# Subject product moved beside the scores, four tokens per register load, setup spread, longer warming

**Profile.** One profiled execution on the slowest core, in us unless ns is written; L12 is line 12 of the kernel. 1 busy time (PEld: TensorE's weight loads), 2 busy tenths in 40 slices (PEclk: granted clock), 3 DMA queues, 4 the chain that ended last, 5 costly groups with the idle time before them and its releaser, 6 DMA issues.

```text
span 221.2 us, 5234 instructions
## 1 busy us (share of the span) xinstructions
PE 210.7 (95%) x1341; PEld 183.7 (83%) x1341; DVE 141.7 (64%) x494; ACT 126.8 (57%) x321; POOL 57.7 (26%) x94
## 2 busy tenths in 40 slices
PE   5979999999999999999999999999999999999944
PEld 1569888998899889998899889988899899987823
DVE  1716864886649763886658763886558672846383
ACT  2547654667556755667456755667457753556231
POOL 3404402332142302341242302341232302140020
PEclk9999999999999999999999999999999999999995
DMA  5799994603049801796049801894059401231101
GB/s 141 244 366 391 345 269 168 236 4 47 1 133 339 239 9 47 243 361 59 0 152 373 174 13 47 263 349 53 31 165 366 53 0 60 86 39 9 52 0 47
DMA packets 18065, 33.06 MB, mean 149 GB/s; under 512 B 2938, under 2 KB 3714, under 8 KB 18050
## 3 DMA queue, kind: packets, MB, share of 16 engines
q1 hardware_dynamic: 15856, 28.65, 36.2%
q0 software_dynamic: 2048, 4.20, 12.4%
q10 hardware_dynamic: 146, 0.03, 0.1%
HBM read 30.78 MB, written 2.10 MB: 149 GB/s over the span
## 4 chain that ended last, share of the span: by engine, by line
PE 94%; DVE 3%; issue 1%; ACT 1%; POOL 0%; ACTq 0%; DVEq 0%; POOLq 0%
PE hb L857 14%; PE ab L907 13%; PE ab L916 7%; PE ab L915 7%; PE ab L914 7%; PE hb L893 7%; PE hb L894 7%; PE hb L892 7%; PE kb L951 3%; PE kb L938 3%; PE fb L851 3%; PE fb L840 3%; PE kb L926 2%; PE kb L944 1%; PE fb L833 1%; PE ab L797 1%
## 5 line engine op out<-in xcount | busy, mean ns | idle before, releaser
L633 DVE SCALAR_TENSOR_TENSOR h_lo<-hb,h_hi 128x512 fp32r<-128x512 f32 x64 | 43.2, 687 | 20.8 <-ACT h_hi L422 20.1
L422 ACT ACTIVATE h_hi<-hb 128x512 fp32r<-128x512 f32 x64 | 36.9, 600 | 13.1 <-PE hb L894 11.8
L907 PEld LDWEIGHTS ab<-h_sel,wo_in 128*128 128x128 f32 x256 | 32.8, 191 | 2.1
L857 PE MATMUL hb<-x2t,wi_in 128*128 128x128 f32 x256 | 33.5, 280 | 0.3 <-DVE x2t L627 0.3
L907 PE MATMUL ab<-h_sel,wo_in 128*128 128x128 f32 x256 | 33.7, 275 | 0.0
L857 PEld LDWEIGHTS hb<-x2t,wi_in 128*128 128x128 f32 x256 | 31.0, 192 | 1.2 <-issue 0.5
L892 PE MATMUL hb<-x2h,swi_h 128*128 128x512 f32 x64 | 29.0, 453 | 0.0
L346 POOL TENSOR_TENSOR x2l<-x2t,x2h 128x512 fp32r<-128x512 f32 x8 | 10.5, 1314 | 70.3 <-ACT x2h L415 70.3
L914 PE MATMUL ab<-h_hi,swo_h 128*128 128x512 f32 x64 | 26.5, 415 | 0.0
L916 PE MATMUL ab<-h_lo,swo_h 128*128 128x512 f32 x64 | 25.4, 397 | 0.0
L915 PE MATMUL ab<-h_hi,swo_l 128*128 128x512 f32 x64 | 25.3, 396 | 0.0
(11 more groups left out here) (171 smaller groups left out, 360.8 us busy)
## 6 DMA issues: line engine op xcount, KB each, us to landing
wi_in<-in_wi SPq DMA_DIRECT2D x32, 256.0 KB, 4.2
wo_in<-in_wo SPq DMA_DIRECT2D x32, 256.0 KB, 5.4
x_in<-in_x SPq DMA_DIRECT2D x8, 256.0 KB, 5.9
wsub<-in_subj_wt POOLq DMA_DIRECT2D x32, 64.0 KB, 3.5
kt<-in_sidet SPq DMA_DIRECT2D x8, 256.0 KB, 5.6
side_in<-in_side SPq DMA_DIRECT2D x8, 256.0 KB, 5.8
emb_in<-in_embed POOLq DMA_DIRECT2D x32, 64.0 KB, 3.4
xt_in<-in_xt SPq DMA_DIRECT2D x7, 256.0 KB, 5.7
```

The costliest lines, as they stand in the source:

```text
L422: nc.scalar.activation(dst, flat(hb[c % NH]), ACT.Relu).then_inc(h_sb, 1)
L633: nc.vector.scalar_tensor_tensor(out=h_lo[c % NH][:], in0=flat(hb[c % NH]), scalar=0.0, in1=h_hi[c % NH][:].bitcast(F32), op0=ALU.max, op1 ...
L857: m = nc.tensor.matmul(hb[k % NH][:, b, :], wi_in[g.p][:, b, k * 128:(k + 1) * 128], x2t[g.p][:, b, :], start=True, stop=True)
L907: m = nc.tensor.matmul(acc[:, b, :], wo_in[g.p][:, b, k, :], h_sel[c % NH][:, b, :], start=k == 0 and b == 0, stop=k == FC - 1, skip_group ...
```

**Timings so far.**

- time, median of 3: 222.66 us (222.33 to 222.75)
- time of the profiled execution: 222.93 us
- its span: 221.2 us
- TensorE busy in the span: 210.7 us (95%)
- VectorE, ScalarE, GpSimd busy: 141.7, 126.8, 57.7 us
- moved by DMA: 33.06 MB, mean 149 GB/s

**Computes.**

```python
def _L0_cond_ref(hidden, W1, b1, v, prompt_type_ids):
    scores = jnp.einsum('bsa,a->bs', jnp.tanh(jnp.einsum('bsd,da->bsa', hidden, W1) + b1), v)
    # mask: prefix, postfix or all but itself, by prompt type
    masked_scores = jnp.where(mask, scores[:, None, :], NEG_INF)
    p = jax.nn.softmax(masked_scores, axis=-1)
    cnt = jnp.sum(mask, axis=-1).astype(hidden.dtype)
    return jnp.einsum('bjl,bld->bjd', p, hidden) / cnt[..., None]

def _L1_cond_ref(x, subject_id, weight, bias):
    return jnp.einsum('bnh,boh->bno', x, weight[subject_id]) + bias[subject_id][:, None, :]

x = x + _L0_cond_ref(x, L0_cond_W1, L0_cond_b1, L0_cond_v, itok_B_0_2)
x = x + _L1_cond_ref(x, itok_B_0_7, L1_cond_weight, L1_cond_bias)
x = x + _L2_cond_ref(...)   # one selected and two shared experts of width 512, gated by token 0
x = x + _L3_cond_ref(...)   # attention over a side input, query shifted by a stage's embedding
```

**Modification.**

- The subject product is made from x^T and the weights (x W^T, tokens in partitions) in `subject`, x is added on VectorE (`subject_sum`), and `pooled` multiplies P + I with the sum. `copy_x1` is gone, and `add_bias` is one operation on the whole group in place of four.
- Four tokens are loaded into registers by one instruction instead of four.
- `zeros`, `ident` and `ones` are set on VectorE instead of GpSimd; v_first has a load of its own; tokens are compared as integers without a conversion first.
- At the start TensorE makes 6 warming products instead of 5, and the 2 later ones are gone; loads of group 1 are issued later.
- In the steps `scores2`, `max2`, `exp2`, `norm2`, `pn_turn`, `copy_pnt` and `pooled` move by a chunk.

```diff
-        def picks(eng, g, row, entries, samples=ALL):
-            return [eng.value_load(toks[0:1, row, bass.ds(g.n * GS + b, 1)], min_val=0, max_val=entries - 1)
-                    for b in range(samples.start, samples.stop)]
+        def picks(engine, g, row, entries):
+            _, values = nc.values_load_multi_w_load_instructions(
+                toks[0:1, row, bass.ds(g.n * GS, GS)], engines=(engine,), min_val=0, max_val=entries - 1)
+            return values
...
+        def subject_bank(g, samples=ALL):
+            if g.first:
+                return hb[samples.start * 2 // GS]
+            return front_bank(g)
...
-                kinds = picks(sp, g, 0, NEXP)
+                kinds = picks(mybir.EngineType.SP, g, 0, NEXP)
...
                 if g.first:
+                    sp.dma_start(bias_rows[:], subj_b).then_inc(ld_bias, 16)
+                    load_xt(fixed(1))
                     load_shared_in()
...
-                load_xt(fixed(1))
                 load_x(g)
-                sp.dma_start(bias_rows[:], subj_b).then_inc(ld_bias, 16)
                 sp.wait_ge(ld_tok, 16)
                 load_mid(g)
+                sp.dma_start(swo_in[:].rearrange("f e c d -> f (e c d)"), swo).then_inc(ld_swo, 16)
                 load_x(fixed(1))
-                sp.dma_start(swo_in[:].rearrange("f e c d -> f (e c d)"), swo).then_inc(ld_swo, 16)
                 sp.dma_start(gate_sb[:], gate_w).then_inc(ld_gate, 16)
...
-            nc.gpsimd.memset(zeros[:], 0.0).then_inc(pool_set, 1)
-            nc.gpsimd.memset(ident[:], 0.0).then_inc(pool_set, 1)
+            nc.gpsimd.memset(side_of[:], 2.0).then_inc(pool_set, 1)
             nc.gpsimd.iota(row_i[:], pattern=[[0, 1]], base=0, channel_multiplier=1).then_inc(pool_set, 1)
-            nc.gpsimd.memset(ones[:], 1.0).then_inc(pool_set, 1)
-            nc.gpsimd.memset(side_of[:], 2.0).then_inc(pool_set, 1)
-            pool.wait_ge(pool_set, 5)
-            nc.gpsimd.affine_select(out=ident[:], in_=ident[:], compare_op=ALU.not_equal, fill=1.0, base=0,
-                                    pattern=[[-1, 128]], channel_multiplier=1).then_inc(ident_set, 1)
+            pool.wait_ge(pool_set, 2)
...
+            def identity():
+                pool.wait_ge(set_dve, 2)
+                nc.gpsimd.affine_select(out=ident[:], in_=ident[:], compare_op=ALU.not_equal, fill=1.0, base=0,
+                                        pattern=[[-1, 128]], channel_multiplier=1).then_inc(ident_set, 1)
...
                 load_wsub(g)
+                identity()
+
+                pool.wait_ge(ld_wi[g.p], 16 * GS)
+                load_wsub(fixed(1))
                 split_x2(g)
-                load_wsub(fixed(1))
...
-            def copy_x1(g, samples=ALL):
-                act.wait_ge(x1_ps, GS * g.n + samples.stop)
-                nc.scalar.copy(x1t[:, samples, :], front_bank(g, samples)[:, samples, :]
-                               ).then_inc(x1_sb, count(samples))
...
+                act.dma_start(v_first[:], v_rows).then_inc(ld_v, 16)
+                act.wait_ge(set_dve, 3)
...
+                copy_pnt(g, early)
+                copy_pnt(g, late)
                 tanh(h)
-                copy_pnt(g, early)
-                copy_x1(g, early)
-                copy_pnt(g, late)
-                copy_x1(g, late)
...
-                    if c == 8 and gf is not None:
-                        copy_pnt(gf)
...
-                            copy_x1(gf)
+                            copy_pnt(gf)
                     if gb_ is not None:
                         if c == 1:
                             gate(gb_)
-                        if c == 7:
+                        if c == 8:
...
+                nc.vector.memset(zeros[:], 0.0).then_inc(set_dve, 1)
+                nc.vector.memset(ident[:], 0.0).then_inc(set_dve, 1)
+                nc.vector.memset(ones[:], 1.0).then_inc(set_dve, 1)
...
-                for b in range(samples.start, samples.stop):
-                    nc.vector.scalar_tensor_tensor(out=x2t[g.p][:, b, :], in0=front_bank(g, samples)[:, b, :],
-                                                   scalar=bias[:, bass.ds(g.n * GS + b, 1)], in1=x1t[:, b, :],
-                                                   op0=ALU.add, op1=ALU.add).then_inc(x2_sb, 1)
+                nc.vector.tensor_tensor(x2t[g.p][:, samples, :], front_bank(g, samples)[:, samples, :],
+                                        bias[:, bass.ds(g.n * GS + samples.start, count(samples))]
+                                        .rearrange("p (b o) -> p b o", o=1).to_broadcast([128, count(samples), S]),
+                                        ALU.add).then_inc(x2_sb, count(samples))
+
+            def subject_sum(g, samples=ALL):
+
+                dve.wait_ge(y_ps, GS * g.n + samples.stop)
+                dve.wait_ge(ld_x[g.p], 16 * (g.turn + 1))
+                nc.vector.tensor_tensor(y[:, samples, :], subject_bank(g, samples)[:, samples, :],
+                                        x_in[g.p][:, samples, :], ALU.add).then_inc(y_sb, count(samples))
...
-                tokens_to_float()
+                kinds()
                 make_masks(g)
+                max1(g, early)
                 counts()
-                max1(g, early)
-                subject_onehot()
                 max1(g, late)
                 norm1(g, early)
+                subject_onehot()
+                subject_sum(g, early)
                 norm1(g, late)
                 copy_bias()
+                dve.wait_ge(bias_set, 1)
+                subject_sum(g, late)
                 add_bias(g, early)
                 add_bias(g, late)
...
-                    if c == 6 and gb_ is not None:
+                    if c == 6 and gf is not None:
+                        subject_sum(gf)
+                    if c == 7 and gb_ is not None:
                         max2(gb_)
-                    if c == 8 and gb_ is not None:
+                    if c == 9 and gb_ is not None:
...
+                if not g.first:
+
+                    pe.wait_ge(y_sb, GS * (g.n + 1))
...
-            def pooled(g, samples=ALL):
-                pe.wait_ge(pnt_sb, GS * g.n + samples.stop)
-                pe.wait_ge(ld_x[g.p], 16 * (g.turn + 1))
-                for b in range(samples.start, samples.stop):
-                    m = nc.tensor.matmul(front_bank(g, samples)[:, b, :], x_in[g.p][:, b, :], pnt[:, b, :],
-                                         start=True, stop=True)
-                m.then_inc(x1_ps, count(samples))
-
             def subject(g, samples=ALL):
-                pe.wait_ge(x1_sb, GS * g.n + samples.stop)
                 if g.first:
                     pe.wait_ge(ld_wsub0[samples.start * 2 // GS], 16 * GS // 2)
                 else:
                     pe.wait_ge(ld_wsub[g.p], 16 * GS * (g.turn + g.p))
+
+                    pe.wait_ge(nmax1_sb, GS * (g.n + 1))
                 for b in range(samples.start, samples.stop):
-                    m = nc.tensor.matmul(front_bank(g, samples)[:, b, :], wsub[g.p][:, b, :], x1t[:, b, :],
+                    m = nc.tensor.matmul(subject_bank(g, samples)[:, b, :], xt_in[g.p][:, b, :], wsub[g.p][:, b, :],
+                                         start=True, stop=True)
+                m.then_inc(y_ps, count(samples))
+
+            def pooled(g, samples=ALL):
+                pe.wait_ge(pnt_sb, GS * g.n + samples.stop)
+                pe.wait_ge(y_sb, GS * g.n + samples.stop)
+                for b in range(samples.start, samples.stop):
+                    m = nc.tensor.matmul(front_bank(g, samples)[:, b, :], y[:, b, :], pnt[:, b, :],
                                          start=True, stop=True)
                 m.then_inc(x2_ps, count(samples))
...
             def front(g):
                 h = fixed(1)
-                pe.wait_ge(pool_set, 1)
-                warm(5)
+                pe.wait_ge(set_dve, 1)
+                warm(6)
                 pe.wait_ge(ld_pack, 16)
                 early, late = HALVES
                 z(g, early)
                 z(g, late)
+                pe.wait_ge(ld_v, 16)
                 scores1(g, early)
                 scores1(g, late)
+                subject(g, early)
+                subject(g, late)
                 z(h)
-                biases()
-                warm(2)
                 pe.wait_ge(ident_set, 1)
                 pn_turn(g, early)
+                biases()
+                pn_turn(g, late)
                 pooled(g, early)
-                pn_turn(g, late)
-                subject(g, early)
                 pooled(g, late)
-                hid_ahead(g, (0, 1), early)
-                subject(g, late)
-                hid_ahead(g, (2, 3), early)
-                hid_ahead(g, (0, 1, 2, 3), late)
+                hid_ahead(g, early)
+                hid_ahead(g, late)
...
-                        if c == 6:
+                        if c == 7:
                             scores2(gb_)
                         if c == 11:
```

(79 more changed lines are left out.)

**Effect.** Slower: a run takes 3.1% more time than it did.

The kernel became slower: 229.26 us median (228.82 to 230.34) against 222.5 us (222.32 to 222.75), a ratio of 1.031 with a 95% interval of 1.0272 to 1.0349. The profiled execution took 230.34 us, the slowest of four; its span is 228.7 us. One execution of a later run, 231.13 us at a lower granted clock than the others, is left out of that run's median.

A forecast was written before the change was run, and what follows sets the result against it. TensorE bounds the steady part, so only the first 18 us gain: 1.2 + 0.45 + 0.55 + about 1.2 less 1.4 for subject products and their wait, 2.0 us; predicted 220.7 us, from 219.4 to 222.6.

The forecast's parts named there:

- The loop and the end should be worth 0.: Steady steps and tail: TensorE bounds them with as many products of the same shape as before, so 0 us gained.
- The start was forecast 2.0 us shorter: First 18 us, where TensorE waits in a chain: gains of 1.2, 0.45, 0.55 and about 1.2 us, less 1.4 us.
- x W^T + x leaves the chain from the probabilities to the hidden products: Start, group 0: copy of x1t (0.38 us) and early subject product (about 0.73 us) leave the chain, 1.2 us with gaps.
- with weights from about 9.5 us on: Start: subject weights of group 0, issued about 1.3 us earlier, were to be there from about 9.5 us.
- the 1.4 us allowed for the subject products and their wait: Start: loss of 1.4 us as subject products (1.2 us, more at half speed) stand before z of group 1.
- The earlier issue of the weights: Start: one register load for four brings the weights' issue, at 6.09 us before, forward by about 1.3 us.
- The rival: Start: new waits keep TensorE slow until the hidden products, costing about 3.8 us more; ends near 224.4 us; slower 0.10.

**Why the prediction was wrong.**

It forecast 220.7 us; 229.26 us was measured. The main cause is one line of the schedule: the scores, maximum, exponentials and normalization of the side attention were moved one chunk later, and the transpose that needs their result was left where it was. With these four calls alone put back, the changed kernel took 224.66 us, 4.6 us less; moved alone in the kernel before, they made it 6.1 us slower (228.49 us), of which the profile shows 4.9 us in the loop and 0.7 us in the tail. The other 2.3 us came from the start, where TensorE waits for loads and then works at half its clock.

- **"The loop and the end should be worth 0." This step failed, and it was the dearest.** The argument counted TensorE's products and found as many as before. It did not ask how far apart a producer and a consumer stand. Before, the normalized probabilities were ready 0.9 us ahead of the transpose. The shift put the exponentials behind the relu of chunk 8 and the normalization behind the h_lo of chunk 9, so each of the six steps took 25.25 us instead of 24.68 us, and the last one 0.97 us more: 4.4 us together. Idle time of ScalarE and VectorE did not help, since what counted was the order of their queues.
- **The start was forecast 2.0 us shorter and was 3.05 us longer in the profile.** That x W^T + x leaves the chain from the probabilities to the hidden products was right. The failed step is "with weights from about 9.5 us on", and with it the 1.4 us allowed for the subject products and their wait. The first pair was there at 8.62 us, the second only at 12.65 us, since one of the four loads took 6.4 us to land. From the end of the scores to z of group 1 it was 5.8 us. With only the side attention put back, the second pair was there at 10.91 us in the profile and that stretch was 3.5 us: still more than 1.4 us.
- **The earlier issue of the weights was right in size, in part by luck.** It was forecast 1.3 us earlier, from one register load in place of four, and came 1.6 us earlier. But at the start the wait in front of the issue fell only from 2.88 us to 2.34 us; about 1.1 us came from the setup that had left GpSimd, which the prediction did not name.
- **The rival named the right mechanism at the start and had its size wrong.** It said that new waits, for weights or for xt of group 1, could keep TensorE slow, until the hidden products ran at half speed. Both loads were late: with the wait for the late weights taken out, TensorE waited for xt instead, z of group 1 ran at half speed again, and the kernel was not clearly faster (227.81 us, ratio 1.0242, 1.0138 to 1.0346). But the hidden products took 3.81 us, full speed; what ran at half speed was the work ahead of them. With the idle stretch filled by 14 warming products that work took 3.46 us instead of 6.08 us and the kernel 227.49 us.
- **A part of the gain that was forecast exists.** With the four calls put back, xt of group 1 issued early and no wait for the late weights, the first step was 1.78 us earlier than before and the kernel took 221.07 us, a ratio of 0.9947 (0.9924 to 0.997). That run multiplied two samples by other samples' weights, so it bounds what repaired loads could give and is not a usable kernel. It gained 1.3 us by the medians where 2.0 us had been forecast; in its profile the tail, at half clock for longer, gave 0.7 us of the 1.78 us back.

What stays open is why the loads at the start landed when they did. The start varies from one execution to the next: the profile of the changed kernel is of its slowest execution, and in the profiles of five other runs that issue the same weights at the same times the slowest of the four loads took 4.4 to 4.7 us, not 6.4 us. So the 3.05 us is one execution's and the 2.3 us are the medians'. Those 2.3 us are what putting the side attention back left over; that they are the start's is seen from the runs that repaired the start, and not from a trace of a typical execution. No run put the side attention back and filled the wait as well, which would give right results: from the two medians (224.66 us less 1.8 us) an estimate is 222.9 us, no gain over before.

**What to carry to other kernels.**

In a pipeline where each engine works in a fixed order, TensorE's amount of work says nothing of a moved call. For each producer that moves, find the consumer, take the slack between them from the trace (0.9 us here), and add what the new place puts ahead of it on every engine in between; here that was a relu and an h_lo. And a product moved ahead of others at the start brings its load with it: ask when the load lands, in more than one execution, since all work behind the wait stands still and then runs slowly. Here the last weights came between 10.7 us and 12.65 us.

**What the runs showed of the hardware.**

- An idle stretch of 3.4 us on TensorE cost more than itself: the granted clock fell to 0.50 (1.2 GHz), and the work behind it took 6.08 us, against 3.46 us where the stretch was filled with products of zeros.
- The granted clock does not tell all at the very start. The kernel before shows 1.00 from 8 to 10 us, yet z of group 1 took 1.71 us there and a product of the same size 0.86 us at 22.03 us. In the changed kernel with its side attention put back, the clock reads 1.00 from 12 to 14 us, and z of group 1 took 1.73 us. Durations of one form, compared, show the half speed that the record misses.
- Speed at the start differs between executions of nearly the same program: the late half of the first scores took 0.68 us in the profile of the changed kernel and 1.19 us in that of the same kernel with only its side attention put back. The page "TensorE: Matmul & The Clock Gate" of the Trainium skill (in "What's actually happening") says that the number of slow matmuls at the start varies from run to run; these two rows agree.
